# Graph attention: TensorE signals each unit's logits and sums from a drain instead of from the last product

## What was changed

The semaphore increment moves from the last product of a unit's logits, and of a unit's sums, to a drain instruction of TensorE that follows it. The products, their order and every wait stay.

```diff
                         for a in range(PARTS):
                             nc.tensor.matmul(f_ps[:, h % FS, u, :], hot_n[:, j % 2, 2 * g + u, :], xr_w[:, h % XR, a, :].bitcast(F32R),
                                              start=(a == 0), stop=False)
-                        last = nc.tensor.matmul(in_heads(f_ps[:, h % FS, u, :]), k.ident[:, :],
-                                                heads_of(xl_e[:, p * T + 2 * h + u, :])[:, :, 0:C], start=False, stop=True)
-                    last.then_inc(f_done, 1)
+                        nc.tensor.matmul(in_heads(f_ps[:, h % FS, u, :]), k.ident[:, :],
+                                         heads_of(xl_e[:, p * T + 2 * h + u, :])[:, :, 0:C], start=False, stop=True)
+                    nc.tensor.drain(fusable=False).then_inc(f_done, 1)
...
                     for u in range(2):
-                        last = nc.tensor.matmul(o_ps[:, o_slot(hh), 0:XW], hot_e[:, j % 2, 2 * g + u, :],
-                                                xl_e[:, pp * T + 2 * hh + u, :], start=(u == 0), stop=(u == 1))
-                    last.then_inc(sum_done, 1)
+                        nc.tensor.matmul(o_ps[:, o_slot(hh), 0:XW], hot_e[:, j % 2, 2 * g + u, :],
+                                         xl_e[:, pp * T + 2 * hh + u, :], start=(u == 0), stop=(u == 1))
+                    nc.tensor.drain(fusable=False).then_inc(sum_done, 1)
```

## The computation

```python
xl = (x @ W_l).reshape(n, H, C)          # n = 6250, H = 4, C = 64
xr = (x @ W_r).reshape(n, H, C)
feat = xl[src] + xr[dst]
feat = jnp.where(feat >= 0, feat, NEG_SLOPE * feat)
logits = jnp.einsum('ehc,hc->eh', feat, att)
seg_max = jax.ops.segment_max(logits, dst, num_segments=n)
ex = jnp.exp(logits - seg_max[dst])
seg_sum = jax.ops.segment_sum(ex, dst, num_segments=n)
alpha = ex / (seg_sum[dst] + 1e-16)
out = jax.ops.segment_sum(alpha[:, :, None] * xl[src], dst, num_segments=n)
```

## Where the time went without the edit

| what | before |
|---|---|
| median of three runs | 2538.15 us |
| profiled execution | 2543.85 us, span 2540.5 us |
| TensorE products busy | 1952.1 us, 77% of the span |
| VectorE busy | 1529.5 us, 60% |
| GpSimd busy | 1369.1 us, 54% |
| ScalarE busy | 1185.0 us, 47% |
| TensorE's products of logits, L1137 and L1139 | 574.3 and 581.8 us |
| TensorE's products of sums, L1150 | 535.4 us |
| VectorE waiting for the logits' products at L1004, releaser PE or remote | 49.3 and 159.3 us |
| ScalarE waiting for sums at L901, releaser PE or remote | 154.6 and 184.3 us |
| GpSimd waiting for sums at L820, releaser PE or remote | 160.7 and 100.3 us |

### Its profile

The page is one execution under the profiler, slowest core; times in us unless marked ns, Lnnn a source line. Parts: engine busy times, 40 slices in busy tenths (PEclk is TensorE's granted clock), DMA queues, the critical chain, the costliest instruction groups (busy, mean ns, idle before and its releaser), DMA issues. The chain is left out here.

```text
span 2540.5 us, 43098 instructions
## 1 busy us (share of the span) xinstructions
PE 1952.1 (77%) x9344; PEld 1650.6 (65%) x9345; DVE 1529.5 (60%) x3518; ACT 1185.0 (47%) x2733; POOL 1369.1 (54%) x1263
## 2 busy tenths in 40 slices
PE   3974887888788877887788778853966619999994
PEld 2754766676676766766676666732855508888884
DVE  5955777877777777777777777889355410111110
ACT  3542555555555555555555555542545403223231
POOL 3346666666666666666666666538003543444442
PEclk9987988999998989898989898975975559999997
DMA  7676666666666666666666666534502345666665
GB/s 217 232 242 194 190 189 189 190 191 189 189 191 190 191 189 188 185 195 186 182 191 190 188 187 181 161 93 126 167 29 102 127 145 134 139 143 147 139 144 142
DMA packets 259359, 430.73 MB, mean 170 GB/s; under 512 B 46025, under 2 KB 130872, under 8 KB 259180
## 3 DMA queue, kind: packets, MB, share of 16 engines
q1 hardware_dynamic: 156320, 227.87, 28.0%
q0 software_dynamic: 66272, 154.09, 23.6%
q10 hardware_dynamic: 36716, 48.20, 6.1%
HBM read 365.32 MB, written 71.10 MB: 172 GB/s over the span
## 5 line engine op out<-in xcount | busy, mean ns | idle before, releaser
L820 POOL DMA_INDIRECT ring<-xl_rows,a_idx x928 | 960.2, 1035 | 515.1 <-issue 245.0
L1137 PE MATMUL a_f_ps<-a_xr_w,a_hot_n 128*128 128x256 f32 x1856 | 574.3, 391 | 64.0 <-ACT a_hot_n L884 32.7
L1139 PE MATMUL a_f_ps<-ring,ident 128*128 128x256 f32 x1856 | 581.8, 395 | 12.1 <-issue 11.9
L1150 PE MATMUL a_o_ps<-ring,a_hot_e 128*128 128x264 f32 x1856 | 535.4, 412 | 47.6 <-issue 29.5
L1137 PEld LDWEIGHTS a_f_ps<-a_xr_w,a_hot_n 128*128 128x128 f32 x1856 | 370.6, 201 | 138.4 <-issue 40.3
L1004 DVE SCALAR_TENSOR_TENSOR a_pos<-a_f_ps,att_cols 128x512 f32<-128x512 f32 x464 | 316.2, 681 | 226.3 <-remote 159.3
L1150 PEld LDWEIGHTS a_o_ps<-ring,a_hot_e 128*128 128x128 f32 x1856 | 366.8, 204 | 131.1 <-issue 56.6
L901 ACT ACTIVATE a_hot_e<-a_far_e,one 128x512 f32<-128x512 f32 x232 | 167.4, 721 | 362.5 <-remote 184.3
L1014 DVE TENSOR_REDUCE a_lg<-a_pos 128x8 f32<-128x512 f32 x464 | 315.9, 681 | 25.0 <-remote 24.3
L1022 DVE TENSOR_TENSOR ring<-ring (+1 forms) x464 | 316.9, 683 | 8.3 <-ACT ring L929 7.0
L1959 POOL DMA_INDIRECT acc_rows<-ring,x_idx x112 | 175.4, 1566 | 262.6 <-DMA acc_rows<-ring,x_idx 125.7
(11 more groups left out here) (323 smaller groups left out, 2114.4 us busy)
## 6 DMA issues: line engine op xcount, KB each, us to landing
a_xr_w<-xr_rows SPq DMA_DIRECT2D x464, 256.0 KB
a_rel_bc<-rel_rows ACTq DMA_DIRECT2D x116, 256.0 KB
x_w<-in_L_ffn_W_dram SPq DMA_DIRECT2D x56, 512.0 KB
ring<-xl_rows,a_idx POOLq DMA_INDIRECT x928
ring<-disp_rows SPq DMA_DIRECT2D x56, 257.0 KB
xr_rows<-xr_parts SPq DMA_DIRECT2D x50, 256.0 KB, 2.1
xl_rows<-xl_sb SPq DMA_DIRECT2D x50, 132.0 KB, 1.7
j_xl<-xl_rows SPq DMA_DIRECT2D x25, 264.0 KB, 2.8
```

Source lines behind the costliest of these rows:

```text
L820: nc.gpsimd.indirect_dma_start(xl_e[:, p * T + 2 * h + u, :], None, k.xl_rows, bass.IndirectOffsetOnAxis(ap=idx[:, p, 2 * h + u:2 * h + u ...
L1137: nc.tensor.matmul(f_ps[:, h % FS, u, :], hot_n[:, j % 2, 2 * g + u, :], xr_w[:, h % XR, a, :].bitcast(F32R), start=(a == 0), stop=False)
L1139: last = nc.tensor.matmul(in_heads(f_ps[:, h % FS, u, :]), k.ident[:, :], heads_of(xl_e[:, p * T + 2 * h + u, :])[:, :, 0:C], start=False, ...
L1150: last = nc.tensor.matmul(o_ps[:, o_slot(hh), 0:XW], hot_e[:, j % 2, 2 * g + u, :], xl_e[:, pp * T + 2 * hh + u, :], start=(u == 0), stop= ...
```

## Timing with the edit

Run time went up by 7.1%.

The changed kernel takes 2719.07 us against 2538.95 us beside it on the same chip: ratio 1.0708, 95% interval 1.0692 to 1.0723. The forecast was 2588 us, 2430 to 2690 us; the direction was right, the size was not, and the time lies above the range.

The account below looks back on a forecast made before the run. Attention was taken as bound by a ring of signals between engines, none full. With drains, 48.5 us dense plus 4 us waits make 52.5 us per chunk against 50.8, times 29 about 49 us more: 2588 us, from 2430 to 2690 us.

Parts of the forecast that it names:

- no work moves and that TensorE had slack: Attention: the change only adds two drains per unit; 16 units need 35.7 us, chunks start 50.8 us apart.
- the waits would shrink from 15 to 4 us per chunk: Attention chunks: a slower TensorE lets VectorE keep up, so of about 15 us of waits 4 us are left.
- a drain costs 0.4 us, 0.8 us per unit: TensorE, behind logits and sums: each drain exposes product overlap and next weight load, 12.8 us per chunk, an estimate.
- overlap of 0.2 us: TensorE products: a pair spans 0.59 us, one record 0.395 us, so about 0.2 us of each overlaps its successor.
- prompt signals could make it faster if a drain cost only 0.2 us: Signals to VectorE seem late; prompt drains would give 46 us per chunk, kernel 2402 us; faster given 0.38.
- a drain might itself have to wait for what makes a signal late: TensorE drains: if so, the loss exceeds the forecast, hence the wide upper side, to 2690 us; slower given 0.52.

## Looking back

### Why the direction was right and the size wrong

The forecast was 2588 us, 2430 to 2690 us: a loss of about 49 us. The loss measured is 180 us, from 2538.95 to 2719.07 us.

The main cause: a drain makes TensorE stand until the products ahead of it are done, and only then are the next group's semaphore waits and weight load worked through. Two drains stretch a unit (the logits of one unit and the sums of an older one) from 2.23 us to 3.32 us in an undisturbed stretch and to 3.46 us in the median. So the 16 units of a chunk take 53 to 55 us where a whole chunk with all its waits took 50.8 us, and TensorE alone becomes the limit. With the drains kept but the signals back on the products the kernel still took 2702.6 us; with both drains and half the gathers left out it took 2704.3 us. Neither the sender of the signal nor the gathers explain the loss.

- **That no work moves and that TensorE had slack: right.** Before, a chunk held 35.7 us of dense units and 15.1 us of waits and turns.
- **That the waits would shrink from 15 to 4 us per chunk: right in kind.** 1.0 to 3.3 us are left; the 4 us was left in the sum without a row to size it, so that it came close is partly luck. The drains add 17.4 us to the units of a chunk at 1.09 us per unit, or 19.7 us at 1.23 us, yet the chunk grew by only 5.6 us, from 50.8 to 56.4 us.
- **That a drain costs 0.4 us, 0.8 us per unit: the term that was mis-sized.** It measured 1.09 us per unit in the undisturbed stretch and 1.23 us in the median, which is 4.6 to 6.9 us per chunk more than forecast; the waits, smaller than the 4 us allowed, take 0.7 to 3.0 us of it back. The chunk came out at 56.4 us in place of 52.5 us, which over 29 chunks is 113 us, and the first turn of the logits came 15.4 us later: together nearly all of the 131 us by which the forecast fell short. What the term left out are the semaphore waits ahead of each group. Before, dense groups followed each other without an idle piece; behind a drain the waits are in the open. With these waits placed ahead of the last product an undisturbed unit fell from 3.32 to 2.91 us and the median unit from 3.46 to 2.92 us. In the changed kernel the logits of every other unit have one wait more, and in most places of a chunk the idle piece ahead of them is 0.41 instead of 0.32 us there: about 0.09 us per wait, an estimate that was not run by itself. What remains, 2.91 - 2.23 = 0.68 us or 0.34 us per drain, is put down to the emptied queue and the weight load, which no run took apart; it is close to the 0.4 us of the forecast. The forecast read its overlap of 0.2 us off two records of 0.395 us that span 0.59 us; these are the two records of one product (464 units have 928 such products and 1856 records). From one product to the next the overlap is 828.36 + 0.59 - 828.79 = 0.16 us, so the size hardly changes.
- **That prompt signals could make it faster if a drain cost only 0.2 us: half true.** Signals became prompt, VectorE taking up sums 0.33 us after their recorded end; but with the signals back on the products and the drains kept it was 0.32 us, so the drain as sender is not what made them prompt. And a drain cost well over 0.2 us.
- **That a drain might itself have to wait for what makes a signal late: not in the changed kernel, but seen in others.** In the changed kernel TensorE is slow enough that its idle pieces are nearly all fixed. With the drain behind the logits alone, which should have been cheap, the kernel took 2679.8 us, 5.7% more than before the change, because drains ended up to some 4 us late; with half the gathers as well it took 2415.0 us, 3.9% less than the kernel before with all its gathers. How a gather in flight holds up a drain on TensorE was not isolated and stays open.

One reading of the trace made a delay too short. In the kernel before, VectorE idles for 2.50 us and takes up logits at 830.42; the forecast set this beside the last logits that TensorE had recorded by then, ending at 828.95. Counted back from the turn of the logits at 845.01, what VectorE takes up belongs to a unit two earlier, so its signal came 5.9 us after the recorded end, 823.90 + 0.60:

```profile
823.90 0.60 PE L1139 MATMUL a_f_ps<-ring,ident 128*128 128x256 f32 x2
```

That these late signals of the kernel before come from the gathers, as the late drains do, is likely, but no run halved the gathers of the kernel before.

The Trainium skill, page "TensorE: Matmul & The Clock Gate", section "Step-by-step: what each phase is for", says that the end of one matmul overlaps the start of the next, so that a stream costs less per matmul than one alone. The trace agrees: where each group has to end by itself, a group costs 0.34 us more even with the waits moved out of the way. Its page "Perfetto Trace Analysis", section "Tensor Engine Instruction (MATMUL, LD_WEIGHTS)", says that the end shown for a matmul is computed and that the signal follows the acknowledged write to PSUM. The trace agrees that the two can part: with the drain behind the logits alone, a drain behind products with a recorded end at 839.61 released VectorE only at 842.83.

### What to carry to other kernels

Price a drain on TensorE by what it uncovers: the end of the last product, each semaphore wait ahead of the next group, and that group's weight load; here 0.34 us per drain plus, as an estimate, 0.09 us per wait. Two drains and six waits per unit make 1.22 us by this, and 1.23 us was measured in the median, enough to fill all the slack. An engine with idle time is not an engine with room for a stall at every unit: set the stretched unit times their number against the whole stage. And where a signal comes microseconds after the recorded end, find out what holds it before changing who sends it.

### What the runs showed of the hardware that was not expected

The fences are windows of 300 us of the kernel before, then of the changed kernel: busy us (and instructions) of TensorE's products, weight loads, VectorE, ScalarE and GpSimd, then granted TensorE clock, DMA share and GB/s.

```profile
800.00:1100.00 300.00, 242.82 (x1175) 205.25 (x1174) 228.42 (x483) 167.09 (x380) 196.48 (x189) 0.91 0.62 187
```

```profile
800.00:1100.00 300.00, 236.26 (x1067) 159.87 (x1068) 212.71 (x432) 152.35 (x344) 191.29 (x169) 1.00 0.59 169
```

The granted clock rose from 0.91 to 1.00 of full speed: many pauses of some 0.3 us left TensorE at its upper level, 2.4 GHz. The kernel before falls to the lower level, 1.2 GHz, after pauses such as the 5.46 us ahead of the turn of the logits at 845.01:

```profile
845.00:848.00 3.00, 2.99 (x9) 2.58 (x10) 2.82 (x5) 2.77 (x7) 2.11 (x3) 0.50 0.82 275
```

So the clock is no part of the loss; it works against it, by how much was not run by itself.

And gathers that are in flight can hold up the end of TensorE's drains by 1 to 4 us, although the products' records run on at full pace: with the drain behind the logits alone TensorE stood 21 times for 0.9 to 4.1 us between 700 and 1000 us, and with half as many gathers never for 0.8 us. Part of that kernel's loss is the clock: behind its pause of 3.38 us the granted clock was 0.50 of full speed from 843 to 847 us, and between 800 and 1100 us it was 0.94, against 1.00 with half the gathers.
